# FFN 3 in groups of four sequences, as a straight-line pipeline, with normalise and factor pass on ScalarE

**Profile.** The page is one execution under the profiler, slowest core; times in us unless marked ns, Lnnn a source line. Parts: engine busy times, 40 slices in busy tenths (PEclk is TensorE's granted clock), DMA queues, the critical chain, the costliest instruction groups (busy, mean ns, idle before and its releaser), DMA issues.

```text
span 901.0 us, 19762 instructions
## 1 busy us (share of the span) xinstructions
PE 586.1 (65%) x5767; PEld 400.7 (44%) x5772; DVE 572.2 (64%) x1842; ACT 386.0 (43%) x873; POOL 284.3 (32%) x614
## 2 busy tenths in 40 slices
PE   5599999977888688785133227999941588522321
PEld 3478787864444455552011114666621365311111
DVE  2576767644777476776888844666665433377774
ACT  1356555533222256664266654555520245232332
POOL 2211111203555433331242263243110333345440
PEclk9899999987999668987555557999965589755555
DMA  8333322210000133430000021333200355100001
GB/s 250 93 67 66 69 60 59 55 36 1 0 0 0 36 80 98 105 93 14 0 0 0 1 52 36 95 83 86 64 9 0 88 132 146 47 0 1 0 0 47
DMA packets 103974, 46.73 MB, mean 52 GB/s; under 512 B 84144, under 2 KB 93424, under 8 KB 103920
## 3 DMA queue, kind: packets, MB, share of 16 engines
q1 hardware_dynamic: 103920, 46.09, 20.5%
HBM read 26.13 MB, written 19.92 MB: 51 GB/s over the span
## 4 chain that ended last, share of the span: by engine, by line
PE 31%; issue 20%; DVE 16%; POOL 8%; DVEq 6%; DMA 6%; POOLq 6%; ACT 4%; SPq 2%; ACTq 1%
DMA scratch_q<-q_parts 3%; PE bank L462 2%; POOL small L1234 2%; DMA stacks<-scratch_q 2%; PE bank L420 2%; PE bank L479 2%; PE bank L583 2%; PE bank L396 2%; PE bank L414 2%; PE bank L555 1%; PE bank L596 1%; PE bank L509 1%; DVE small L1304 1%; PE bank L431 1%; SPq L355 1%
## 5 line engine op out<-in xcount | busy, mean ns | idle before, releaser
L1472 DVE TENSOR_REDUCE mx<-bank 128x4 f32<-128x512 f32 x160 | 103.9, 684 | 24.7 <-PE bank L420 22.8
L850 ACT ACTIVATE probs<-bank 128x512 f32<-128x512 f32 x160 | 90.9, 595 | 56.9 <-PE bank L441 51.8
L1114 POOL TENSOR_TENSOR stats<-stats,half_neg 128x1 f32<-128x1 f32 x64 | 35.2, 549 | 197.2 <-DVE stats L1443 189.9
L792 PE MATMUL bank<-ident_bf,yq 128*128 128x128 bf16 x16 | 4.6, 286 | 68.5 <-DVE yq L1866 68.5
L1454 DVE TENSOR_TENSOR x_sb<-bank,x_sb 128x128 f32 (+1 forms) x64 | 18.5, 289 | 45.8 <-PE bank L583 22.7
L479 PE MATMUL bank<-probs,v_slot 128*9 128x128 f32 x1024 | 44.8, 290 | 3.1 <-ACT probs L850 0.4
L1487 DVE SCALAR_TENSOR_TENSOR resid<-bank,w_bias_cols,q_parts 128x128 f32<-128x128 f32 x48 | 16.8, 350 | 46.9 <-ACT q_parts L896 46.9
L1165 POOL CAST q_parts<-resid 128x128 bf16<-128x128 f32 x48 | 14.2, 296 | 97.9 <-DVE resid L1487 97.9
L504 PE MATMUL bank<-w_ident,xn 128*128 128x128 f32 x64 | 21.9, 342 | 32.3 <-DVE xn L1448 21.4
L882 ACT ACTIVATE xn_t<-bank 128x128 f32<-128x128 f32 x64 | 17.7, 277 | 56.6 <-PE bank L504 55.0
L437 PE MATMUL bank<-stacks 48*128 48x128 bf16 x512 | 40.8, 233 | 1.5 <-DVE shift_t L1508 1.2
(11 more groups left out here) (288 smaller groups left out, 1805.3 us busy)
## 6 DMA issues: line engine op xcount, KB each, us to landing
stacks<-scratch_k SPq DMA_DIRECT2D x64, 96.0 KB, 2.2
stacks<-scratch_q SPq DMA_DIRECT2D x64, 96.0 KB, 2.2
scratch_k<-k_parts SPq DMA_DIRECT2D x48, 96.0 KB, 1.8
scratch_q<-q_parts SPq DMA_DIRECT2D x48, 96.0 KB, 1.9
scratch_k<-k_parts SPq DMA_DIRECT2D x48, 64.0 KB, 1.7
scratch_q<-q_parts SPq DMA_DIRECT2D x48, 64.0 KB, 1.8
stacks<-scratch_k SPq DMA_DIRECT2D x16, 192.0 KB, 2.7
stacks<-scratch_q SPq DMA_DIRECT2D x16, 192.0 KB, 2.4
```

The source lines that it names most:

```text
L850: activation(probs[:, slot, :], bank[2 + u % 2][:, :], ACT.Tanh if layer == 3 else ACT.Exp, scale=float(d) ** -0.5).then_inc(sm["p"], 1)
L1114: tt(stats[:, s, 9:10], stats[:, s, 8:9], half_neg[:, :], ALU.pow).then_inc(ln_rstd, 1)
L1472: reduce(mx[:, sM, at * UNIT:(at + 1) * UNIT], bank[u % 2][:, :].rearrange("p (h k) -> p h k", h=UNIT), AX.X, ALU.max).then_inc(sm["mx"], 1)
```

**Timings so far.**

- time, median of three: 904.42 us (903.49 to 904.74)
- profiled execution: 902.79 us, span 901.0 us
- granted TensorE clock, mean of the span: 0.776
- busy: PE, PEld, DVE, ACT, POOL: 586.1, 400.7, 572.2, 386.0, 284.3 us
- 820 to 830 us, inside FFN 3: PE, DVE, ACT, POOL busy: 3.85, 8.00, 3.82, 4.22 us
- the same, granted TensorE clock: 0.50

**Task.**

```python
def _layernorm(x, axis=-1, eps=1e-05):
    m = jnp.mean(x, axis=axis, keepdims=True)
    v = jnp.var(x, axis=axis, keepdims=True)
    return (x - m) / jnp.sqrt(v + eps)
...
def rmsnorm(x):
    return x * jax.lax.rsqrt(jnp.mean(x * x, axis=-1, keepdims=True) + EPS)
def act_quant(x):
    scale = 127.0 / jnp.clip(jnp.max(jnp.abs(x), axis=-1, keepdims=True), 1e-05)
    q = jnp.clip(jnp.round(x * scale), -128.0, 127.0) / scale
    return x + jax.lax.stop_gradient(q - x)
def weight_quant(w):
    scale = 1.0 / jnp.clip(jnp.mean(jnp.abs(w)), 1e-05)
    q = jnp.clip(jnp.round(w * scale), -1.0, 1.0) / scale
    return w + jax.lax.stop_gradient(q - w)
def bitlinear(x, w, b):
    xq = act_quant(rmsnorm(x))
    wq = weight_quant(w)
    return jnp.einsum('bsd,fd->bsf', xq, wq) + b
h = bitlinear(x, w1, b1)                  # 128 -> 512
h = jax.nn.gelu(h, approximate=False)
return bitlinear(h, w2, b2)               # 512 -> 128
...
x = x + _L3_ffn_ref(_layernorm(x, axis=-1), L3_ffn_w1, L3_ffn_b1, L3_ffn_w2, L3_ffn_b2)
```

**Change tried.** The steps of FFN 3 over single sequences become rounds over groups of four, written out without a loop, in the order in which each engine shall do them. The scales of four input rows (of the next group) and of four hidden rows stand side by side in eight columns of one tile, so that each small operation of VectorE is done once for eight. The maxima are taken by one reduction for four rows, and the rounding passes are wider. Normalising the input (VectorE before) is done by ScalarE with a scale and a bias for each token, and so is the first rounding pass of the hidden row, which multiplies by the factor and adds the rounding constant. Four banks hold the products with w1 instead of two. The first group's head is issued within the last steps of attention 3. Several semaphores are merged (one `gate` for four, the ones of `S2L` and `prep["quant"]` into `prep`). In the diff "..." marks what is left out, the bodies of the removed steps among it; these stand above.

```diff
@@ -174,6 +174,11 @@
+        work3 = sb("work3", [P, 4, F1])
+        cols3 = sb("cols3", [P, 2, 8, 8])
+        w_inv3 = sb("w_inv3", [P, 8])
...
@@ -780,34 +783,55 @@
                         early(g - 2, g - 2, 0)
                 products(B // GROUP - 1)
-            def ffn3_step():
+            def ffn3():
                 f = F[3]
...
+                def turn_inputs(r):
+                    pe.wait_ge(f["yq"], r + 1)
+                    wait(pe, f["yT"], r)
+                    for j in range(GROUP):
+                        last = tr(bank_bf[0][:, j * P:(j + 1) * P], yq[:, j, :], ident_bf[:, :])
+                    last.then_inc(f["yT_ps"], 1)
+                def products(r):
+                    pe.wait_ge(f["yT"], r + 1)
+                    for j in range(GROUP):
+                        wait(pe, f["h"], (r - 1) * GROUP + j + 1)
+                        mm(bank[(1, 7, 2, 3)[j]][:, :], yq_t[:, j, :], w31_q[:, :], start=True, stop=True
                            ).then_inc(f["g_ps"], 1)
...
+                def turn_hidden(g, j):
+                    n = g * GROUP + j
+                    pe.wait_ge(f["hh"], 2 * g + j // 2 + 1)
+                    wait(pe, f["hT"], n - 1)
+                    for c in range(4):
+                        last = tr(bank_bf[(4, 6)[j % 2]][:, c * P:(c + 1) * P], hq[:, j, c * P:(c + 1) * P],
+                                  ident_bf[:, :])
+                    last.then_inc(f["hT_ps"], 1)
+                def down(g, j):
+                    pe.wait_ge(f["hT"], g * GROUP + j + 1)
+                    if j == 0:
+                        wait(pe, x_done, 7 * B + g * GROUP)
+                    for c in range(4):
+                        last = mm(bank[5][:, j * D:(j + 1) * D], hq_t[:, j, c * P:(c + 1) * P], w32_q[:, c, :],
+                                  start=c == 0, stop=c == 3)
+                    last.then_inc(f["o_ps"], 1)
+                turn_inputs(0)
+                pe.wait_ge(S[3]["p"], 2 * B)
+                pe.wait_ge(S[3]["ot"], B)
+                products(0)
+                for r in range(1, B // GROUP + 2):
+                    if r >= 2:
+                        for j in range(GROUP):
+                            turn_hidden(r - 2, j)
+                            if j:
+                                down(r - 2, j - 1)
+                        down(r - 2, GROUP - 1)
+                    if r < B // GROUP:
+                        turn_inputs(r)
+                        products(r)
...
@@ -1056,24 +1080,70 @@
                     if 0 <= g - 2 < EARLY:
                         early(g - 2, g - 2, 0)
-            def ffn3_step():
+            def inputs3(r):
+                st = stats4_[:, r % 2, :, :]
+                act.wait_ge(ln_rstd, 7 * B + (r + 1) * GROUP)
+                wait(act, F[3]["yq"], r)
+                for j in range(GROUP):
+                    activation(xn[:, j, :], x_sb[:, r * GROUP + j, :], ACT.Identity, scale=st[:, j, 9:10],
+                               bias=st[:, j, 10:11]).then_inc(F[3]["xn"], 1)
+            def ffn3_head(e, k, c):
+                if e == EARLY - 1:
+                    inputs3(0)
+            def ffn3():
                 f = F[3]
...
+                def inputs_turned(r):
+                    act.wait_ge(f["yT_ps"], r + 1)
+                    wait(act, f["g_ps"], r * GROUP)
+                    activation(yq_t[:, :, :].rearrange("p s w -> p (s w)"), bank_bf[0][:, 0:GROUP * P], ACT.Copy
+                               ).then_inc(f["yT"], 1)
+                def gelu(g, j):
+                    n = g * GROUP + j
+                    act.wait_ge(f["h"], n + 1)
+                    activation(hid[:, j, 0:F1], gated[:, j, 0:F1], ACT.Gelu).then_inc(f["e"], 1)
+                def squares(g, j):
+                    activation(gated[:, j, 0:F1], hid[:, j, 0:F1], ACT.Square,
+                               accum_out=cols3[:, (g + 1) % 2, 6, j:j + 1]).then_inc(f["sg"], 1)
+                def scaled(g, j):
+                    if j == 0:
+                        act.wait_ge(f["sc"], g + 2)
+                        wait(act, f["hh"], 2 * g)
+                    activation(work3[:, j, :], hid[:, j, 0:F1], ACT.Identity, scale=cols3[:, (g + 1) % 2, 4, j:j + 1],
+                               bias=act_c[:, 4:5]).then_inc(f["p1"], 1)
+                def hidden_turned(g, j):
+                    act.wait_ge(f["hT_ps"], g * GROUP + j + 1)
+                    wait(act, f["o_ps"], (g - 1) * GROUP + j + 1)
+                    activation(hq_t[:, j, :], bank_bf[(4, 6)[j % 2]][:, 0:F1], ACT.Copy).then_inc(f["hT"], 1)
+                inputs_turned(0)
+                inputs3(1)
+                for r in range(1, B // GROUP + 2):
+                    for j in range(GROUP):
+                        if r >= 2:
+                            hidden_turned(r - 2, j)
+                        if r <= B // GROUP:
+                            gelu(r - 1, j)
+                    if r <= B // GROUP:
                         act.drain()
...
+                        for j in range(GROUP):
+                            squares(r - 1, j)
+                        scaled(r - 1, 0)
+                        scaled(r - 1, 1)
+                        if r < B // GROUP:
+                            inputs_turned(r)
+                        scaled(r - 1, 2)
+                        scaled(r - 1, 3)
+                    if r + 1 < B // GROUP:
+                        inputs3(r + 1)
             pipeline(act, attention_step(0), 4, early=ffn0_step(), after=2)
             turned_weights()
@@ -1082,8 +1152,8 @@
             ffn1(attention_step(2))
             pipeline(act, attention_step(2), 4, first=EARLY)
             ffn2(attention_step(3))
...
+            pipeline(act, attention_step(3), 4, first=EARLY, early=ffn3_head, after=1)
+            ffn3()
         @block.gpsimd
         def _(pool):
...
+                                               bass.bass_isa.ReduceOp.max).then_inc(prep["all"], 1)
                 for t in range(EARLY):
                     early(t, t, 0)
-            def ffn3_step():
+            def deviations3(r):
+                st = stats4_[:, r % 2, :, :]
+                pool.wait_ge(ln_var, 7 * B + (r + 1) * GROUP)
+                tt(st[:, :, 10], st[:, :, 6], act_c[:, 3:4].to_broadcast([P, GROUP]), ALU.mult)
+                tt(st[:, :, 9], st[:, :, 8], half_neg[:, 0:1].to_broadcast([P, GROUP]), ALU.pow)
+                pool.drain()
+                tt(st[:, :, 10], st[:, :, 10], st[:, :, 9], ALU.mult).then_inc(ln_rstd, GROUP)
+                tt(st[:, :, 11], st[:, :, 7], st[:, :, 9], ALU.mult)
+                pool.drain()
+                tt(st[:, :, 11], st[:, :, 11], st[:, :, 9], ALU.mult)
+                pool.drain()
+                tt(st[:, :, 11], st[:, :, 11], rms_eps[:, :].to_broadcast([P, GROUP]), ALU.add)
+                pool.drain()
+                tt(cols3[:, r % 2, 1, 4:8], st[:, :, 11], half_neg[:, 0:1].to_broadcast([P, GROUP]), ALU.pow
+                   ).then_inc(F[3]["fx"], 1)
+            def ffn3_head(e, k, c):
+                if e == 0:
+                    deviations3(0)
+            def ffn3():
                 f = F[3]
...
+                def outputs_base(g):
+                    seqs = slice(g * GROUP, (g + 1) * GROUP)
+                    pool.wait_ge(ln_var, 7 * B + (g + 1) * GROUP)
+                    tt(y2[:, seqs, :], x_sb[:, seqs, :], bias_rows[:, B32:B32 + 1, :].to_broadcast([P, GROUP, D]),
+                       ALU.add)
+                def deviations_hidden(g):
+                    ss = cols3[:, (g + 1) % 2, 6, 0:4]
+                    pool.wait_ge(f["sg"], (g + 1) * GROUP)
+                    tt(ss, ss, inv_f1[:, :].to_broadcast([P, GROUP]), ALU.mult)
+                    pool.drain()
+                    tt(ss, ss, rms_eps[:, :].to_broadcast([P, GROUP]), ALU.add)
+                    pool.drain()
+                    tt(cols3[:, (g + 1) % 2, 1, 0:4], ss, half_neg[:, 0:1].to_broadcast([P, GROUP]), ALU.pow
+                       ).then_inc(f["pw"], 1)
+                deviations3(1)
+                for r in range(1, B // GROUP + 1):
+                    outputs_base(r - 1)
+                    deviations_hidden(r - 1)
+                    if r + 1 < B // GROUP:
+                        deviations3(r + 1)
             pipeline(pool, attention_step(0), 1)
             pool.wait_ge(L0x["vv"], 3 * B)
@@ -1289,8 +1376,8 @@
             ffn1(attention_step(2))
             pipeline(pool, attention_step(2), 0, first=EARLY)
             ffn2(attention_step(3))
...
+            pipeline(pool, attention_step(3), 2, first=EARLY, early=ffn3_head, after=1)
+            ffn3()
...
@@ -1819,73 +1906,117 @@
                     if 0 <= g - 1 < EARLY:
                         early(g - 1, g - 1, 0)
-            def ffn3_step():
...
+            def stats3(r):
+                st = stats4_[:, r % 2, :, :]
+                dve.wait_ge(x_done, 6 * B + (r + 1) * GROUP)
```

(145 more changed lines are left out.)

33 lines of the change are left out of this document (6 added, 27 removed).

**Estimate beforehand.** With ScalarE pacing, rounds of 16 us per four sequences were to replace 27 to 28; with head and tail the last stage takes 68 us instead of 114. Of 46 us saved, 2 were given back: 860 us, range 852 to 872.

**After the run.** Run time went down by 5.0%.

The kernel after the change takes 859.12 us (median; 855.19 to 860.91) beside 904.23 us (903.49 to 904.74, median of four) before: the ratio is 0.9496, 95% interval 0.9461 to 0.953. So 45 us are gone.

A forecast was written before the change was run, and what follows sets the result against it.

The forecast's parts named there:

- VectorE truly waits for GpSimd's power: Last stage before the change: VectorE once waits 0.69 us for GpSimd's power although its queue is full of work.
- the engine that paces the round: Last stage after the change: ScalarE becomes the pacing engine, its round summing to 16 us per four sequences.
- the two waits that the sum had: ScalarE's round: waits for GpSimd's power (about 1.7 us with two small passes) and VectorE's rounding (1.5 with turned inputs).
- VectorE's share per group: Last stage: column work done once for four sequences and passes given to ScalarE shorten VectorE's work to an estimated 14 us.
- four copies and four Gelus: ScalarE's round in the last stage: 0.60 and 0.62 us each, 4.9 us together.
- GpSimd's passes and power, with both hand-overs: ScalarE's round: wait for GpSimd's power over four columns, with two small passes about 1.7 us.
- VectorE's five column passes, to the start of the factor pass: ScalarE's round in the last stage: VectorE's five column passes count for 1.3 us.
- four factor passes: ScalarE's round in the last stage: four passes multiplying by the factor, 0.60 us each, 2.4 us.
- turned inputs with the wait: ScalarE's round in the last stage: the turned inputs with the wait for VectorE's rounding, 1.5 us.
- four normalising passes: ScalarE's round in the last stage: four passes that normalise the input, 1.1 us together.
- The head: Start of the last stage: about 5 us from head to first Gelu, table load included.
- Another 2 us were given back: Taken off the 46 us gain for semaphore latencies and an attention tail in which VectorE now waits for ScalarE.

**Why the prediction was right.**

The forecast was 860 us, and 859.12 us was measured. The mechanism held; several sizes in the sum were off, in both directions, and that they met within 1 us is partly luck. The main cause of the 45 us: before, every one of the 16 sequences paid one turn through VectorE's column passes, GpSimd's power and the waits around them, and after, four groups of four pay it. Measured by the two traces, the last stage went from 114.5 to 68.3 us, 46.2 us less; the rest of the kernel gave nothing (it ended 1.8 us later in the profiled execution).

**What bounded the stage before.** The prediction said that VectorE, ScalarE and GpSimd take turns and that VectorE truly waits for GpSimd's power, 0.69 us of a step of 6.7. That holds: with the power done twice in the kernel before, the step grew to 7.39 us, the stage by 11.6 us, and VectorE's idle time by 11.5. An idle time of a tenth of a step was on the path as fully as the busy time around it. Two readings of the step were off: it has 20 passes of VectorE and not about 22 (865.29 to 871.97 us), and nine of them, less than half, work on one column.

**Grouping is what pays.** With groups of two instead of four the kernel took 869.75 us and its stage 81.8: rounds of 9.53 us for two sequences beside 15.3 for four, thus 3.8 us per round and 2.9 us per sequence. Four rounds instead of eight save 4 x 3.8 = 15 us in that account; less of it shows (81.8 - 68.3 = 13.5), since the head and tail of larger groups are longer. A straight line through the two group sizes gives 6.65 us for a group of one, near the 6.7 us of the kernel before. That points to the number of rows in a round, and not to the four banks or the new order of work, but these were not tried alone.

That the loop went brought next to nothing. Where the loop of the kernel before starts over, VectorE idles 0.43 us, and that step still takes 6.70 us (818.42 to 825.12), since the wait for the power behind it is shorter, 0.40 instead of 0.68:

```profile
822.82 0.29 DVE L1439 BATCH_NORM_STATS2 stats<-x_sb 128x6 f32 x1 [0.43 <-issue]
...
825.12 0.34 DVE L1853 TENSOR_SCALAR small<-small,stats 128x1 f32<-128x1 f32 x2 [0.40 <-POOL stats L1281]
```

**Moving work to ScalarE pays little.** The change also gave normalising and the factor pass to ScalarE. Put back on VectorE, with the groups kept, they left the time at 860.14 us, not to be told from the kernel after. By the traces the three full rounds grew from 15.3, 15.3 and 15.7 us to 16.4, 16.2 and 16.7, and the stage from the end of the last attention product grew by 3.0 us (69.0 to 72.0). So the move is worth 1 to 3 of the 45 us, and grouping, with the wider passes that come with it, the rest.

The prediction gave this move no price of its own but called ScalarE the engine that paces the round. In the kernel after that is so: ScalarE works 11.6 of the 15.3 us and its idle 3.6 us are the two waits that the sum had. But it paces only narrowly. With the two passes back on VectorE, ScalarE works 7.4 us of a round of 16.2 and VectorE 13.1: VectorE then sets the pace, and the round is 0.9 us longer. VectorE's share per group after the change was put at 14 us and is 11 (44.5 us for four).

**The terms of the sum.** The round came out at 15.3 us where 16 were forecast, because of terms that missed in both directions:

| term of a round | forecast, us | trace, us |
|---|---|---|
| four copies and four Gelus | 4.9 | 4.2 |
| four squares with readout | 2.9 | 2.6 |
| GpSimd's passes and power, with both hand-overs | 1.7 | 1.9 |
| VectorE's five column passes, to the start of the factor pass | 1.3 | 1.0 |
| four factor passes | 2.4 | 2.9 |
| turned inputs with the wait | 1.5 | 1.1 |
| four normalising passes | 1.1 | 1.5 |

ScalarE's passes overlap: a copy and a Gelu of 0.59 and 0.62 us start 1.0 us apart as a pair, so durations added up were too much. The factor pass costs 0.80 us alone and 0.73 in sequence, where 0.60 was taken from the copy. The factor pass and the normalising pass have a scale and a bias that are read from a column, and copy and Gelu (0.63 us) have none. The Trainium skill gives a rule for this (ScalarE: Activation LUTs, "What ACT_TABLE_LOAD costs"): with constants an activation takes 186 ns and 0.833 ns per element, each operand read from a column adds about 93 ns, and instructions one behind the other overlap by about 93 ns. The estimate from that page for 512 elements with two such operands is 799 ns, and the trace has 803; for 128 elements 479, and the trace has 482. By that page the two terms would have come to 2.8 and 1.5 us, and the trace agrees.

**Head and tail.** Forecast: 5 us to the first Gelu, a first round of 13, two of 16, a last of 13, a tail of 5. Measured, from the last attention add: 6.3, 13.9, 15.3, 15.8, 12.1, 5.0. The errors cancel to within 1 us. The head is the term that was put too low: ScalarE first waits for GpSimd's power and normalises the second group, until 787.8 us, and only then loads its table in 1.28 us and starts the first Gelu at 789.12.

Another 2 us were given back for semaphore latencies and the attention tail. Of these the trace shows 0.7: the last add of attention 3 stood behind the first group's column passes and rounding on VectorE and started at 782.78 us, though its product was done at 782.09. Nothing on the way to the first Gelu needs its result. That the part ahead of the stage ended 1.8 us later than before fits the 2 us by luck: the other 1.1 us lie ahead of that product, and executions differ there by more: the kernel with the columns apart, the same as the kernel after up to this mark, had it at 776.8 us.

**Eight columns in one set.** Done as two sets of four, the column passes take 1.03 us once more, and two of the three rounds that have both sets grew by 1.0 to 1.1 us, the other by 2.4. Of its 1.4 us more, 0.9 are a rounding pass that ran beside a wide add of GpSimd, and 0.4 are idle time of unknown cause. The kernel took 860.68 us, and the spread of its times, several microseconds, hides the effect; by the trace this part of the change is worth 3 us.

**A pass beside GpSimd's wide add.** VectorE's first column pass of the third round takes 1.08 to 1.09 us instead of 0.17 in three kernels: the one after, the one with the passes put back, and the one with the columns apart. Each time it starts 0.2 us behind the start of GpSimd's add over 128x512 and ends 0.01 to 0.03 us behind its end (827.56 and 827.53 us in the kernel after). With groups of two, where the add is half as wide and ends at 846.47 us, such a pass took 0.54 us and ended at 846.50. In this round GpSimd has no next group to prepare, so the add follows right behind the power. In the kernel after, ScalarE's wait for the factors grows with it, from 2.95 to 3.87 us. So giving GpSimd's add another place might save 0.9 us; that the add is the cause is read from these rows, and no run moved it.

**What to carry to other kernels.**

Where engines hand over to each other inside a step, count what a step pays once (starts of column passes, a power, hand-overs) apart from what it pays for its data, and do the first for as many rows as the buffers hold: here 3.8 us per round beside 2.9 us per sequence. Before moving work from a busy engine to a free one, ask whether it stands in one of the busy engine's waits; here 16 sequences' worth of two passes moved for a gain of 1 to 3 us. Idle time of a few tenths between two hand-overs is not slack if nothing else in the queue may go ahead: doubling the suspected wait tells it in one run.

**What was not expected of the hardware.**

- Some passes of VectorE run on until a wide add of GpSimd beside them ends, or 0.3 us longer: a pass over 128x8 took 1.09 us instead of 0.17, a rounding pass over 128x512 1.36 instead of 0.43, a pass over 128x4 0.40 instead of 0.17 (788.96 us in the kernel after). VectorE's statistics passes (787.57 to 788.88 us, beside the add from 788.07) kept their usual times.
- GpSimd's power takes 0.55 us for one column, 1.01 for four and 1.65 for eight: an estimate from these three is 0.4 us once and 0.16 per column, and the two columns of the kernel with groups of two took 0.70. So it is far from free in width. VectorE's passes on eight columns take 0.11 to 0.20 us where nothing disturbs them, no more than those on one before (0.16 to 0.21).
- The granted TensorE clock was 0.50 in the stage before and 0.55 after: the lower of its two levels (1.2 GHz) throughout before and for most of the stage after, with TensorE busy 30 of 114.5 and 24 of 68.3 us. What the higher level would give this chain wasn't tried.
